# Causal linear-attention scores: from one fp32 product to three fp16 products of high and low parts

### What does this kernel compute?

```python
q, k, v = xn @ Wq.T, xn @ Wk.T, xn @ Wv.T
phi_q, phi_k = elu(q) + 1, elu(k) + 1            # per head, chunks of 128
kv = einsum('bhncd,bhnce->bhnde', phi_k, v)
S_prev, Z_prev = exclusive cumulative sums of kv and of phi_k.sum(chunk)
A = where(tril, einsum('bhncd,bhnsd->bhncs', phi_q, phi_k), 0)
num = A @ v + phi_q @ S_prev
den = A.sum(-1) + phi_q @ Z_prev + 1e-6
y = num / den
out = x + y @ Wp.T + bp + quantise(xn @ H) @ ternary(W).T
```

### What was edited?

The scores' product of phi_k and phi_q becomes three fp16 products that add up in PSUM: high keys with high queries, high keys with low queries, low keys with high queries. The row tiles, the columns and the banks stay as they are, so a chunk has 96 matmuls in place of 32. The high part of a chunk's queries is cast on ScalarE, the low part is a subtraction on VectorE, both of 128x512 elements per chunk, into two buffers that take turns. The scores of chunk 0 now wait for the keys' low parts, and each chunk's scores for its queries' low part.

```diff
--- before.py
+++ after.py
@@ -118,6 +118,7 @@
         k_tok = sb("k_tok", [P, TILES, E], F32)
         k_hi, k_lo = sb("k_hi", [P, KC, GROUP], F16), sb("k_lo", [P, KC, GROUP], F16)
         kt_hi, kt_lo = sb("kt_hi", [P, TILES, E], F16), sb("kt_lo", [P, TILES, E], F16)
+        q_hi, q_lo = sb("q_hi", [P, 2, KC, CHUNK], F16), sb("q_lo", [P, 2, KC, CHUNK], F16)
         a_sb = sb("a_sb", [P, KC, HPB * CHUNK], F32)
         s_diag = sb("s_diag", [P, 2, KC * PAIR], F32)
         z_cum = sb("z_cum", [P, KC, GROUP], F32)
@@ -212,6 +213,7 @@
         khi_ready = [sem(f"khi_ready{m}") for m in range(KC)]
         klo_ready = [sem(f"klo_ready{m}") for m in range(KC)]
         k_turned = sem("k_turned")
+        qhi_ready, qlo_ready = sem("qhi_ready"), sem("qlo_ready")
         ktok_ready = sem("ktok_ready")
         kv_full = sem("kv_full")
         s_ready = sem("s_ready")
@@ -593,12 +595,19 @@
                     wait(act, qt_ready[(j + 2) % TILES], 16 * (i + j // 2))
                     act.activation(q16[:, j % 2, :], u_round[:, j, :], ACT.Copy, bias=-ROUND).then_inc(q_cast[j], 1)
 
+                def query_high(j):
+                    if j == 0:
+                        act.wait_ge(q_ready, KC * (i + 1))
+                    wait(act, a_full, TILES * i + j - 1)
+                    act.activation(q_hi[:, j % 2, :, :], phi_q[:, :, cols(j)], ACT.Copy).then_inc(qhi_ready, 1)
+
                 def next_x(t):
                     if not last:
                         layer_norm_apply(i + 1, t, xhi_ready[t])
 
                 hadamard_odd(0)
                 values(0)
+                query_high(0)
                 hadamard_odd(1)
                 act.wait_ge(den_full, i + 1)
                 wait(act, inv_stored, 16 * i)
@@ -606,16 +615,19 @@
                 values(1)
                 hadamard_odd(2)
                 hadamard_odd(3)
+                query_high(1)
                 move_residual()
 
                 round_off(0)
                 values(2)
+                query_high(2)
                 next_x(0)
                 round_off(1)
                 next_x(1)
 
                 y_high(0)
                 values(3)
+                query_high(3)
                 next_x(2)
                 drain_ffn(i, 0)
                 round_off(2)
@@ -776,7 +788,14 @@
                     dve.wait_ge(u_small, 3 * at + 2)
                     dve.reciprocal(u_inv[:, t:t + 1], u_max[:, t:t + 1]).then_inc(u_small, 1)
 
+                def query_low(j):
+                    dve.wait_ge(qhi_ready, TILES * i + j + 1)
+                    wait(dve, a_full, TILES * i + j - 1)
+                    dve.tensor_tensor(q_lo[:, j % 2, :, :], phi_q[:, :, cols(j)], q_hi[:, j % 2, :, :],
+                                      ALU.subtract).then_inc(qlo_ready, 1)
+
                 butterfly(0)
+                query_low(0)
                 butterfly(1)
                 if not last:
                     layer_norm_stats(i + 1, TILES - 1)
@@ -825,12 +844,14 @@
                         low_part(i + 1, t, xlo_ready[t])
 
                 mask_scores(0)
+                query_low(1)
                 add_state(0)
                 quantise(1)
                 quantise(2)
                 divide(0)
 
                 mask_scores(1)
+                query_low(2)
                 add_state(1)
                 quantise(3)
                 next_low(0)
@@ -838,6 +859,7 @@
                 divide(1)
 
                 mask_scores(2)
+                query_low(3)
                 add_projections(i, 0)
                 add_state(2)
                 divide(2)
@@ -993,14 +1015,18 @@
                     if j == 0:
                         pe.wait_ge(u_pairs, 2 * (TILES * i + 2))
                         pe.wait_ge(v_ready, TILES * i + 2)
-                        pe.wait_ge(q_ready, KC * (i + 1))
+                        for m in range(KC):
+                            pe.wait_ge(klo_ready[m], TILES * (i + 1))
                     else:
                         pe.wait_ge(a_ready, 2 * (TILES * i + j))
+                    pe.wait_ge(qlo_ready, TILES * i + j + 1)
                     for m in range(KC):
-                        for h in range(HPB):
-                            rows = slice(h * HEAD_DIM, (h + 1) * HEAD_DIM)
-                            mm = pe.matmul(ps_r[:, h, m * CHUNK:(m + 1) * CHUNK], phi_k[rows, m, cols(j)],
-                                           phi_q[rows, m, cols(j)], start=True, stop=True, skip_group_check=True)
+                        for at, (k_part, q_part) in enumerate(((k_hi, q_hi), (k_hi, q_lo), (k_lo, q_hi))):
+                            for h in range(HPB):
+                                rows = slice(h * HEAD_DIM, (h + 1) * HEAD_DIM)
+                                mm = pe.matmul(ps_r[:, h, m * CHUNK:(m + 1) * CHUNK], k_part[rows, m, cols(j)],
+                                               q_part[rows, j % 2, m, :], start=(at == 0), stop=(at == 2),
+                                               skip_group_check=True)
                     mm.then_inc(a_full, 1)
 
                 def carried_values(j):
```

### What does the profiler show before the change?

The page is one execution under the profiler, slowest core; times in us unless marked ns, Lnnn a source line. Parts: engine busy times, 40 slices in busy tenths (PEclk is TensorE's granted clock), DMA queues, the critical chain, the costliest instruction groups (busy, mean ns, idle before and its releaser), DMA issues.

```text
span 2016.7 us, 61248 instructions
## 1 busy us (share of the span) xinstructions
PE 1975.4 (98%) x24146; PEld 1061.3 (53%) x24146; DVE 1629.5 (81%) x2445; ACT 1194.9 (59%) x2007; POOL 1343.3 (67%) x1186
## 2 busy tenths in 40 slices
PE   4999999999999999999999999999999999999998
PEld 3555555555555555555555555555555555555554
DVE  7888778877778878788878788887788787788785
ACT  4655656656556656556556556565566565566563
POOL 4666766666766666766667666667666667666674
PEclk7999999999999999999999999999999999999999
DMA  4443334443334434344334344433343333443332
GB/s 153 88 99 89 93 75 115 100 102 91 83 85 112 98 94 101 65 105 107 97 89 103 64 115 103 99 91 84 84 115 97 99 96 76 92 110 97 91 84 60
DMA packets 399754, 191.63 MB, mean 95 GB/s; under 512 B 355952, under 2 KB 356080, under 8 KB 399728
## 3 DMA queue, kind: packets, MB, share of 16 engines
q1 hardware_dynamic: 399728, 191.27, 40.0%
HBM read 72.68 MB, written 34.60 MB: 53 GB/s over the span
## 4 chain that ended last, share of the span: by engine, by line
PE 93%; DVE 3%; POOL 1%; issue 1%; DMA 1%; ACT 1%; POOLq 0%; SPq 0%; DVEq 0%; ACTq 0%
PE ps_r L889 32%; PE ps_o L889 18%; PE ps_r L952 8%; PE ps_o L952 8%; PE ps_r L1002 7%; PE ps_y L1042 6%; PE ps_o L908 6%; PE ps_y L1012 4%; PE ps_t L1030 2%; PE ps_y L943 2%; DVE z_cum L743 1%; PE ps_y L889 1%; DVE phi_k L734 0%; POOL y_lo L443 0%; DMA z_cum<-den_rows 0%
## 5 line engine op out<-in xcount | busy, mean ns | idle before, releaser
L542 ACT ACTIVATE phi_e<-ps_r,g_neg 128x512 f32<-128x512 f32 x256 | 175.9, 687 | 309.9 <-PE ps_r L889 307.8
L800 DVE TENSOR_TENSOR a_sb<-ps_r,causal 128x1024 f32<-128x1024 f32 x256 | 300.8, 1216 | 25.9 <-PE ps_r L1002 25.9
L432 POOL TENSOR_TENSOR k_tok<-kt_hi,kt_lo 128x512 f32<-128x512 f16 x128 | 147.4, 1162 | 223.0 <-DVE z_cum L754 223.0
L438 POOL TENSOR_TENSOR ffn<-ffn,ws_row 128x512 f32<-128x512 f32 x128 | 169.3, 1323 | 174.5 <-ACT ffn L521 174.5
L743 DVE TENSOR_TENSOR_SCAN z_cum<-phi_k,z_carry 128x512 f32<-128x512 f32 x128 | 271.4, 2120 | 8.1 <-DVE phi_k L734 0.5
L393 POOL TENSOR_TENSOR o_sb<-both,xb 128x512 f32<-128x512 f32 x128 | 204.7, 1599 | 70.0 <-DVE both L656 70.0
L521 ACT ACTIVATE ffn<-ps_o,u_max 128x512 f32<-128x512 f32 x128 | 87.7, 685 | 233.9 <-PE ps_o L908 233.9
L426 POOL TENSOR_TENSOR k_lo<-phi_k,k_hi 128x512 f16<-128x512 f32 x128 | 204.3, 1616 | 27.4 <-ACT k_hi L530 27.4
L443 POOL TENSOR_TENSOR y_lo<-y_sb,y_hi 128x512 f16<-128x512 f32 x128 | 148.4, 1159 | 109.7 <-ACT y_hi L585 109.7
L384 POOL TENSOR_TENSOR u_round<-u_pair 128x256 f32<-128x256 f32 x256 | 178.4, 729 | 34.0 <-DVE u_pair L764 34.0
L544 ACT ACTIVATE phi_z<-ps_r,phi_scale,g_qk 128x512 f32<-128x512 f32 x256 | 197.5, 771 | 0.0
(11 more groups left out here) (187 smaller groups left out, 4554.8 us busy)
## 6 DMA issues: line engine op xcount, KB each, us to landing
x_in<-in_L_attn_x_dram SPq DMA_DIRECT2D x32, 1024.0 KB, 5.5
z_cum<-den_rows SPq DMA_DIRECT2D x128, 256.0 KB, 4.5
out_dram<-o_sb SPq DMA_DIRECT2D x32, 1024.0 KB, 4.5
xt_hi<-xh SPq DMA_TRANSPOSE x128, 2.4
xt_lo<-xl SPq DMA_TRANSPOSE x128, 2.4
kt_hi<-k_hi SPq DMA_TRANSPOSE x128, 3.8
kt_lo<-k_lo SPq DMA_TRANSPOSE x128, 3.0
qt<-q SPq DMA_TRANSPOSE x128, 2.4
```

Of the source, the lines that this page charges most:

```text
L432: pool.tensor_tensor(k_tok[:, j, :], kt_hi[:, j, :], kt_lo[:, j, :], ALU.add).then_inc(ktok_ready, 1)
L438: pool.tensor_tensor(ffn[:, j % 2, :], ffn[:, j % 2, :], ws_row[:], ALU.mult).then_inc(ffn_ready, 1)
L542: act.activation(phi_e[:, m % 2, :], ps_p[m % 2], ACT.Relu, scale=g_neg[:, w:w + 1]).then_inc(parts, 1)
L800: dve.tensor_tensor(a_sb[:, 2 * b:2 * b + 2, :].rearrange("p m (h n) -> p h m n", h=HPB), ps_r[:, :, 2 * b * CHUNK:2 * (b + 1) * CHUNK].re ...
```

### What were the times without the change?

| | |
|---|---|
| time, median of 3 runs | 2018.86 us (2017.63 to 2020.49) |
| time of the profiled execution | 2018.41 us |
| its span | 2016.7 us |
| mean granted TensorE clock | 0.993 |
| TensorE matmul busy | 1975.4 us (98%), 24146 instructions |
| TensorE weight load busy | 1061.3 us (53%) |
| VectorE busy | 1629.5 us (81%) |
| GpSimd busy | 1343.3 us (67%) |
| ScalarE busy | 1194.9 us (59%) |
| chain that ended last | PE 93%, DVE 3%, the rest 1% or less each |
| of it the scores, PE ps_r L1002 | 7% |

### What did the forecast say?

The prediction took TensorE to bound the kernel, busy 1975.4 of 2016.7 us. It summed 2018.9 + 31 (longer scores) + 8 (waits on VectorE and ScalarE) = 2058 us, expected between 2036 and 2110.

### Faster or slower?

The edit cost 9.9% of the run time.

The change made the kernel slower: 2219.55 us (median of 4 runs, 2214.36 to 2221.66) against 2018.24 us, a ratio of 1.0994 with a 95% interval of 1.098 to 1.1008. That is 201 us more.

The account below looks back on a forecast made before the run.

Parts of the forecast that it names:

- TensorE's own cost: Scores on TensorE: 96 fp16 matmuls in 24 rounds take 1.34 us, 0.24 us more per chunk, 31 us over 128 chunks.
- The pace: Score matmuls on TensorE: four fp16 row tiles assumed to share a 56 ns slot, 14 ns a matmul.
- What VectorE gains: VectorE: four more subtractions per group, costing only what they make TensorE wait.
- slack at the mask: Masks of the later chunks: over a microsecond of slack there to take up the added work.
- 8 us for all waits: Waits on the fuller VectorE and ScalarE: 0.25 us added per group, 8 us.
- that step of the prediction: VectorE: each of the four added subtractions per group takes about 0.69 us.
- the first mask of a group: Chunk 0: idle time absorbs most of the cast and subtraction; mask perhaps 0.2 us later, covered by TensorE's longer scores.

### Why the prediction named the right side by luck, for a wrong reason, and far too small a loss

The main cause of the 201 us is the low parts of the queries, four subtractions per group on VectorE: they make TensorE wait, and its clock falls behind the wait. With the casts on ScalarE and the three fp16 products but without VectorE's subtractions the kernel took 1993.5 us, faster than before; with the subtractions and without the casts it took 2198.4 us.

**TensorE's own cost: wrong in sign.** The prediction counted 96 fp16 matmuls a chunk, 24 rounds of 56 ns or 1.34 us, and made of that 31 of its 39 us. The profile of the kernel before counts 32 score instructions a chunk, and the text ahead of the prediction took them for 32 matmuls, but the kernel's loops issue 16 (4 feature blocks, 4 heads): an fp32 matmul stands in this profile as two instructions. Three fp16 products are thus 48 matmuls, not 96, and the page counts 2048 more TensorE instructions in all (24146 to 26194), 16 a chunk. The pace was right: 12 rounds at about 0.056 us, 0.78 us in all with the change of tiling, where fp32 took 1.10 us. So the term was -41 us and not +31, and a slower kernel was foretold by luck: what carried the forecast has the other sign. With the scores changed alone the kernel took 1994.0 us, 25 us less than before.

**What VectorE gains: the size and the place were wrong.** The prediction took 0.69 us for each subtraction, looked for slack at the mask only, and added 8 us for all waits; TensorE's four new waits come to 166 us. The parts made alone, with the fp32 scores kept, cost 218 us. Three things were missed.

First, it stopped at the mask. VectorE works in order, and behind the mask of chunk 2 stands the addition of output and ternary layer, which frees the PSUM bank (ps_o) that the ternary layer of chunk 1 writes: TensorE waits for it there. Before, VectorE was idle for 0.41 us ahead of that mask and 0.31 us ahead of that addition, and that was all its slack. The rows of VectorE's timeline before:

```profile
1008.97 1.29 DVE L661 TENSOR_TENSOR xl<-xn,xh 128x512 f16<-128x512 f32 x2
1010.20 0.69 DVE L811 TENSOR_TENSOR y_sb<-ps_y,z_cum 128x512 f32<-128x512 f32 x1
1011.30 2.36 DVE L800 TENSOR_TENSOR a_sb<-ps_r,causal 128x1024 f32<-128x1024 f32 x2 [0.41 <-PE ps_r L1002]
1013.97 0.75 DVE L656 SCALAR_TENSOR_TENSOR both<-ps_o,g_out,ffn 128x512 f32<-128x512 f32 x1 [0.31 <-PE ps_o L889]
```

and the same stretch after, with the subtractions ahead of it:

```profile
1031.88 0.67 DVE L794 TENSOR_TENSOR q_lo<-phi_q,q_hi 128x512 f16<-128x512 f32 x1
...
1037.76 1.56 DVE L794 TENSOR_TENSOR q_lo<-phi_q,q_hi 128x512 f16<-128x512 f32 x1
...
1040.57 3.32 DVE L673 TENSOR_TENSOR xl<-xn,xh 128x512 f16<-128x512 f32 x2
1043.82 0.68 DVE L830 TENSOR_TENSOR y_sb<-ps_y,z_cum 128x512 f32<-128x512 f32 x1
1044.42 2.34 DVE L819 TENSOR_TENSOR a_sb<-ps_r,causal 128x1024 f32<-128x1024 f32 x2
1046.68 1.37 DVE L794 TENSOR_TENSOR q_lo<-phi_q,q_hi 128x512 f16<-128x512 f32 x1
1047.98 0.74 DVE L668 SCALAR_TENSOR_TENSOR both<-ps_o,g_out,ffn 128x512 f32<-128x512 f32 x1
```

Taken from start to next start, the three subtractions put off the addition by 0.60 + 1.48 + 1.30 us and the longer pair of xl (3.25 against 1.23) by 2.02 us, 5.4 us together; less the 0.72 us of old slack that is 4.7 us. In the trace the addition starts 4.4 us after the last matmul that it needs (1043.21 + 0.38 = 1043.59), where before it started at once. TensorE then waits 3.16 us for it, after 1.05 us for the division (y_sb) that stands behind the pair of xl. With the subtraction of chunk 3 moved behind the addition that wait fell to 1.86 us and the time to 2165.2 us.

Second, VectorE's subtractions take about twice as long when GpSimd works beside them: q_lo took 0.67 us at 1031.88, 1.56 us at 1037.76 and 1.37 us at 1046.68, with a median of 1.33 us over all 128. GpSimd's operations beside the last two:

```profile
1037.62 1.16 POOL L445 TENSOR_TENSOR y_lo<-y_sb,y_hi 128x512 f16<-128x512 f32 x1 [2.77 <-ACT y_hi L587]
...
1046.36 1.15 POOL L450 TENSOR_TENSOR xl<-xn,xh 128x512 f16<-128x512 f32 x1
```

The pair of xl went from 1.29 to 3.32 us although nothing in it was changed. It had been pushed under two GpSimd operations, the scaling of the ternary layer's result and the sum of the transposed keys. With those two cut to 4 of 512 columns the pair took 1.29 us again and the kernel 2088.5 us, 131 us less. So that step of the prediction, a duration read from a row where GpSimd was idle, was too low by a factor of two for most subtractions. The division (y_sb), which has one input in PSUM, took 0.69 us before the change too while GpSimd worked beside it, at 1010.20 above:

```profile
1009.92 1.48 POOL L438 TENSOR_TENSOR ffn<-ffn,ws_row 128x512 f32<-128x512 f32 x1 [1.22 <-ACT ffn L521]
```

The Trainium skill, page "SBUF — State Buffer", section "Who interferes with whom", says that a VectorE instruction with two SBUF inputs contends with a GpSimd instruction that reads SBUF, and that the port pair they share is an exclusive lock. The rows above agree, for xl and q_lo have two SBUF inputs and y_sb has one, and each of the two long q_lo ends 0.54 us after the GpSimd operation that began before it (1039.32 after 1038.78, and 1048.05 after 1047.51).

Third, it left out the clock. Behind the wait of 3.16 us the granted clock is 0.50, half speed, in the 5.2 us from 1048.80 to 1054.00. Against the same work one chunk later, or at full clock, the ternary layer loses 0.89, the values 0.85, the scores 0.62 (1.40 against 0.78) and the output product 0.47 us (3.17 against 2.70), 2.8 us per group. Over 30 groups that is an estimated 85 us. The pages bear it out: with the same TensorE work but no subtractions and no casts TensorE was busy for 1936.7 us, in the whole change for 2013.2 us, 77 us more.

**The sum as the trace has it:** 166 us of TensorE waits, 85 us of half clock, less 41 us for 128 scores that are 0.32 us shorter, is 210 us, against 201 measured. With the scores alone only 25 of the 41 us arrived, because TensorE, being earlier, then waited up to 18 us for the values' eviction on ScalarE and the butterflies on VectorE; in the whole change these waits are among the 166.

**What was right:** that the extra work on ScalarE and the first subtraction would hardly delay the first mask of a group. In the kernel with casts and no subtractions the time is that of the kernel with neither, 1993.5 and 1994.0 us. The first subtraction took 1.31 us, but the mask behind it began only 0.32 us later, counted from the first score matmul (2.74 us against 2.42), and TensorE did not wait for it; 0.2 us had been foretold. The butterflies behind that subtraction did make TensorE wait 0.44 us a group (13.3 us in all), in part because its scores are over sooner. Also right was the pace of the fp16 row tiles, four in a slot of 56 ns. The range, 2036 to 2110 us, ended 110 us below the result.

The 131 us of the lighter GpSimd divide by the tables of waits and of busy time: the four waits fell by 76 us (165.6 to 89.9) and TensorE's busy time, the same matmuls, by 56 us (2013.2 to 1957.3). What stays open is whether the clock would have fallen behind the wait of 3.16 us without the one of 1.05 us ahead of it: every run that has the first has one of 0.5 to 1.1 us ahead of it too.

### What carries over to other kernels?

Before putting work on an engine that runs in order, follow its queue to everything that another engine awaits, not only to the next result: here the slack was 0.72 us, and three subtractions of 3.4 us were put ahead of the addition and made two old ones 2.0 us longer. Price an operation between SBUF tiles on VectorE with GpSimd's timeline beside it, and ask which old operations it will push under GpSimd's. Count matmuls from the loops, as an fp32 one may be two instructions in the profile.

### What did the runs show of the hardware that was not expected?

- Three fp16 products on four row tiles (32x128) are faster than one fp32 product: 0.78 against 1.10 us for 16 tile products of 128 columns, four tiles sharing a slot of about 0.056 us.
- A wait of 3.16 us cost an estimated 2.8 us more by the clock that fell behind it. The lower clock followed a wait of 1.86 us as well (0.50 for 5.2 us), with one of 1.05 us ahead of it, while behind a wait of 1.74 us without the other it stayed at 1.00.
- VectorE's fp32 subtraction of 128x512 between SBUF tiles took 0.69 us before the change, mostly with GpSimd idle, and 1.64 us after it with GpSimd at work (medians of the 66 xl).
